# A graph-attention and expert kernel: the order of TensorE's work in a step, routing at a step's end, index loads ahead, early copies, a ring of eight

**Profile.** One profiled execution on the slowest core, in us unless ns is written; L12 is line 12 of the kernel. 1 busy time (PEld: TensorE's weight loads), 2 busy tenths in 40 slices (PEclk: granted clock), 3 DMA queues, 4 the chain that ended last, 5 costly groups with the idle time before them and its releaser, 6 DMA issues. The chain is left out here.

```text
span 2657.8 us, 63611 instructions
## 1 busy us (share of the span) xinstructions
PE 2079.7 (78%) x16766; PEld 1597.1 (60%) x16767; DVE 1712.4 (64%) x5628; ACT 1043.2 (39%) x3237; POOL 1784.7 (67%) x1823
## 2 busy tenths in 40 slices
PE   5547777788778788888888888888887866888886
PEld 4435555555556565666666666666666655676675
DVE  5545556566666676667677777787778775564432
ACT  3522323333333333333343434444555433454342
POOL 1167777777777777777777777777765546666654
PEclk9767788888888898989899999999988987898998
DMA  4574443444443444444444444444432354554554
GB/s 158 174 184 109 109 108 108 109 109 109 108 108 108 108 109 109 109 108 109 108 109 109 109 109 108 109 109 109 116 108 79 84 147 126 122 123 92 103 97 56
DMA packets 163839, 297.98 MB, mean 112 GB/s; under 512 B 40896, under 2 KB 102558, under 8 KB 163680
## 3 DMA queue, kind: packets, MB, share of 16 engines
q0 software_dynamic: 96384, 238.69, 35.7%
q1 hardware_dynamic: 53760, 52.01, 6.6%
q10 hardware_dynamic: 13568, 5.85, 0.8%
HBM read 250.47 MB, written 47.53 MB: 112 GB/s over the span
## 5 line engine op out<-in xcount | busy, mean ns | idle before, releaser
L801 POOL DMA_INDIRECT arena<-node_rows,column_data x1568 | 1484.8, 947 | 566.4 <-issue 473.4
L1236 PE MATMUL bank<-arena 128*128 128x260 f32 x3904 | 1080.7, 426 | 9.2 <-DVE arena L1799 8.5
L1236 PEld LDWEIGHTS bank<-arena 128*128 128x128 f32 x3904 | 800.1, 214 | 207.5 <-DVE arena L1799 71.8
L1799 DVE SCALAR_TENSOR_TENSOR arena<-bank,arena 128x512 f32<-128x512 f32 x976 | 663.3, 682 | 0.7 <-issue 0.7
L1766 DVE TENSOR_TENSOR_SCAN scan_ring<-flag_ring,bank 32x128 f32<-32x128 f32 x244 | 99.5, 408 | 480.2 <-PE bank L1289 455.5
L1754 DVE TENSOR_TENSOR arena<-bank,col_ring 128x512 f32<-128x512 f32 x488 | 325.9, 668 | 17.2 <-ACT col_ring L916 17.2
L1019 ACT ACTIVATE arena<-bank 128x1024 bf16<-128x1024 bf16 x244 | 249.7, 1023 | 220.8 <-PE bank L1261 220.8
L1012 ACT ACTIVATE acc<-acc,keep x976 | 260.6, 338 | 176.2 <-DVE acc L1834 108.5
L929 ACT ACTIVATE score_ring<-arena 128x32 f32 x244 | 63.0, 258 | 563.5 <-SPq L661 458.6
L833 POOL DMA_INDIRECT out_dram<-arena x108 | 179.1, 1658 | 146.9 <-DVE arena L1935 73.3
L1261 PE MATMUL bank<-ident_b,arena 128*128 128x128 bf16 x1952 | 212.0, 238 | 83.3 <-DVE arena L1754 79.0
(11 more groups left out here) (278 smaller groups left out, 2132.6 us busy)
## 6 DMA issues: line engine op xcount, KB each, us to landing
arena<-node_rows,column_data POOLq DMA_INDIRECT x1568
arena<-slot_rows SPq DMA_DIRECT2D x54, 260.0 KB, 2.8
node_rows<-acc SPq DMA_DIRECT2D x7, 910.0 KB, 10.4
arena<-in_x SPq DMA_DIRECT2D x7, 768.0 KB, 4.8
out_dram<-acc SPq DMA_DIRECT2D x7, 768.0 KB
ew<-in_L_ffn_expert_w SPq DMA_DIRECT2D x18, 256.0 KB
flag_rows<-ew SPq DMA_DIRECT2D x8, 512.0 KB, 8.3
flag_ring<-flag_rows ACTq DMA_DIRECT2D x244, 16.0 KB
```

The lines of the kernel that those rows point to most:

```text
L801: pool.indirect_dma_start(raw(g % SLOTS)[:, j * ROW:(j + 1) * ROW], None, node_rows, bass.IndirectOffsetOnAxis(ap=idx_tab[:, g * TILES + j ...
L1236: last = pe.matmul(bank[6 + v % 2][:, 0:ROW], onehot32(v)[:, j * P:(j + 1) * P], weighted(v)[:, j * ROW:(j + 1) * ROW], start=(j == 0), st ...
L1799: dve.scalar_tensor_tensor(parts[:, q, 0:HEAD_DIM], weight[:, q, :].to_broadcast([P, 2 * HEADS, HEAD_DIM]), CAP, rows[:, q, 0:HEAD_DIM], A ...
```

**Starting point.**

| what | value |
|---|---|
| time, median of 3 runs | 2654.54 us (2654.4 to 2662.72) |
| the profiled execution: its own time, and its span | 2659.52 us, 2657.8 us |
| TensorE, VectorE, ScalarE, GpSimd busy | 78%, 64%, 39%, 67% |
| granted TensorE clock, mean | 0.89 of full speed |
| last sum of a step added on VectorE | 2186.5 us |
| last add to the output issued | 2648.2 us |

**Task.**

```python
x = x + gnn(layernorm(x), src, dst)
#   e   = leaky_relu(alpha_s[src] + alpha_d[dst]);  m = segment_max(e, dst)
#   ex  = exp(e - m[dst]);  s = segment_sum(ex, dst)
#   out = segment_sum(h[src] * (ex / s[dst]), dst) + bias
x = x + ffn(layernorm(x))
#   router: softmax(relu(f @ w1 + b1) @ w2 + b2), top 2, softmax of the two
#   expert: relu(f @ W1[e] + b1[e]) -> relu(. @ W2[e] + b2[e]) -> . @ W3[e] + b3[e]
#   the two experts' outputs are summed with the routing weights
```

**Change tried.**

- TensorE: the first four tiles' sums now stand ahead of the expansion of maxima and the turning of scores, the last four behind it (it was six and two), and the routing's matmuls stand at the end of a step in place of ahead of its sums.
- VectorE: from step 204 on, the window and slot of the next step are loaded into registers in the middle of the step.
- The routed rows of blocks 1 and 2 are written by ScalarE in the last steps (into the gather slots, as these fall free) and no longer behind them; the names of block 1 are written by VectorE in step 244.
- The steps end at 246 instead of 251: what is left of block 2's routing is done among the first tiles' work.
- Tiles: names and gates stand in a ring of 8 and no longer of 4. The four later blocks begin two tiles later and need one tile less; their scatters come two tiles later.

```diff
-LAST_STAGE, SPACING = 12, 7
+LAST_STAGE, SPACING = 11, 7
+RING = 8
+AGAIN_AT = {STEPS - 2: (1, range(0, 3)), STEPS - 1: (1, range(3, BW)), STEPS: (2, range(0, 3)), STEPS + 1: (2, range(3, BW))}
 def first_tile_of(b):
-    return SPACING * (b - ROUTED_FIRST) - 5
+    return SPACING * (b - ROUTED_FIRST) - 3
-        yn = [column_data[...]] + [arena[:, 3 * BN + i * YN:3 * BN + (i + 1) * YN] for i in range(3)]
+        yn = [column_data[...]] + [raw((NG + i) % SLOTS)[:, 0:YN] for i in range(3)]
...
# GpSimd: which pairs of scatters come ahead of add_tile(j)
-                for at in range(0 if j == 0 else j + EARLY, j + EARLY + 1):    # EARLY = 3
+            def pairs_at(j):
+                if j == 0:
+                    return range(0, 4)
+                if j < 4:
+                    return range(j + 3, j + 4)
+                return range(j + 1, j + 2) if j >= 6 else ()
...
# ScalarE, end of a step's routing
+                if k in AGAIN_AT:
+                    b, windows = AGAIN_AT[k]
+                    act.wait_ge(msg_set, 4 * (NG - SLOTS + b + NW - 1))
+                    for t in windows:
+                        normal_row(b, t, yn_row(b, t)).then_inc(yn_again, 1)
...
# ScalarE, behind the steps
-            for b in range(1, ROUTED_FIRST):
-                for t in range(BW):
-                    normal_row(b, t, yn_row(b, t)).then_inc(yn_again, 1)
...
# TensorE, a step
-                    if type(it) is int:
-                        route_pe(k)
-                    for part in range(3):
+                    for part in range(2):
                         pe.wait_ge(msg_set, k * 4 + (part - 3))
                         sum_rows(range(part * 2, part * 2 + 2))
...
                 if on(-1):
+                    pe.wait_ge(msg_set, k * 4 - 1)
+                    sum_rows(range(4, 6))
                     pe.wait_ge(msg_set, k * 4)
                     sum_rows(range(6, 8)).then_inc(agg_ps, 1)
-                if type(it) is int and not on(-1):
+                if type(it) is int:
                     route_pe(k)
...
# VectorE, a step: behind the second of four weightings
+                if type(it) is int and k >= LAST_LOOPED:
+                    if on(1):
+                        ahead["window", k + 1] = window_of(it, u + 1)
+                    if on(0):
+                        ahead["slot", k + 1] = slot_of(it, u)
...
# VectorE, names and gates of a tile
-                if j >= 4:
-                    dve.wait_ge(joined, 32 * (j - 3))
+                if j >= RING:
+                    dve.wait_ge(joined, 32 * (j - RING + 1))
...
# VectorE, behind the steps
+            LEFT = ROUTED_FIRST - 1
+            first_layer(0)
+            gates_dve(LEFT)
+            dve.wait_ge(r_set, turned(STEPS + 2))
+            place_dve(LEFT, bank[1][:, 428:512])
+            name_rows(LEFT).then_inc(yn_named, 1)
+            first_layer(1)
+            take_weights(0, w2_now, ew2, h2_ps, w2_set)
+            meta_dve(0)
```

More of the change, by code:

```diff
@@ L83 @@
 assert all(NG - 1 + (b + 1) * BW - 1 < LAST_LOOPED + ROUTE_SPACING * b - 2 for b in range(ROUTED_FIRST))
-ROUTE_END = LAST_LOOPED + ROUTE_SPACING * (ROUTED_FIRST - 1) + ROUTE_LAST
 TURN_0 = 8
+AGAIN_AT = {STEPS - 2: (1, range(0, 3)), STEPS - 1: (1, range(3, BW)), STEPS: (2, range(0, 3)), STEPS + 1: (2, range(3, BW))}
 SCALED_AT = {1: (0, 1, 2), 2: (3, 4), 3: (5, 6)}
@@ L451, in gnn_moe_program @@
         YN = BW * RW
-        ynt, rht = arena[:, 0:2 * BN], arena[:, 2 * BN:3 * BN]
-        yn = [column_data[:, LIST * 2 * TILES - YN:LIST * 2 * TILES]] + [arena[:, 3 * BN + i * YN:3 * BN + (i + 1) * YN] for i in range(3)]
-        at = [3 * BN + 3 * YN]
+        yn = [column_data[:, LIST * 2 * TILES - YN:LIST * 2 * TILES]] + [raw((NG + i) % SLOTS)[:, 0:YN] for i in range(3)]
+        at = [raw_at + 3 * RAW]
+        assert NG % SLOTS == 0
         def yn_of(b):
@@ L466, in late @@
             return arena[:, at[0] - cols:at[0]]
+        ynt, rht = late(2 * BN), late(BN)
         xg = [late(2 * RW) for _ in (0, 1)]
@@ L470, in gnn_moe_program @@
         og = [late(2 * TT) for _ in range(3)]
-        gate_of = [late(2) for _ in range(4)]
-        name_of = [late(2).bitcast(i32) for _ in range(4)]
+        gate_of = [late(2) for _ in range(RING)]
+        name_of = [late(2).bitcast(i32) for _ in range(RING)]
         xrow = ew3[:, 0:BW * DIM]
@@ L832, in add_tile @@
                 for s in range(2):
-                    pool.indirect_dma_start(out, bass.IndirectOffsetOnAxis(ap=name_of[j % 4][:, s:s + 1], axis=0),
+                    pool.indirect_dma_start(out, bass.IndirectOffsetOnAxis(ap=name_of[j % RING][:, s:s + 1], axis=0),
                                             og[j % 3][:, s * DIM:(s + 1) * DIM], None, compute_op=ALU.add).then_inc(joined, 16)
@@ L837, in _ @@
             scatter_rows(1, range(2 * BW))
-            EARLY = 3
+            def pairs_at(j):
[4 more added lines that the diff above has]
+                return range(j + 1, j + 2) if j >= 6 else ()
             for j in range(NT):
-                for at in range(0 if j == 0 else j + EARLY, j + EARLY + 1):
+                for at in pairs_at(j):
                     b, n = 2 + at // BW, 2 * (at % BW)
@@ L858, in iterate @@
                     body(it, u, lambda off: True)
-            for k in range(LAST_IT * UNROLL, max(STEPS + 2, ROUTE_END + 1)):
+            for k in range(LAST_IT * UNROLL, STEPS + 2):
                 body(k // UNROLL, k % UNROLL, lambda off: 0 <= k + off < STEPS)
@@ L959, in route_act @@
             def route_act(k):
-                for b, o in routed_at(k):
+                for b, o in routed_at(k - 1):
                     if 0 <= o - TURN_0 <= BW:
-                        act.wait_ge(r_ps, turned(k) + 1)
+                        act.wait_ge(r_ps, turned(k - 1) + 1)
                         if o - TURN_0 < BW:
@@ L1085, in gate_bias @@
                     act.activation(gated_bias[j % 2][:, s * DIM:(s + 1) * DIM], eb3[:, bass.ds(e * DIM, DIM)], ACT.Copy,
-                                   scale=gate_of[j % 4][:, s:s + 1]).then_inc(bias_set, 1)
+                                   scale=gate_of[j % RING][:, s:s + 1]).then_inc(bias_set, 1)
             for k in range(first_tile_of(ROUTED_FIRST), NT):
@@ L1094, in _ @@
                 for b, s in stages(k):
+                    if s == 4:
+                        turn_act(b, (0, 1))
                     if s == 5:
-                        turn_act(b, (0, 1))
+                        turn_act(b, (2, 3))
                     if s == 6:
-                        turn_act(b, (2, 3))
-                    if s == 7:
                         router_act(b)
@@ L1106, in _ @@
                 for b, s in stages(k):
+                    if s == 1:
+                        std_act(b)
                     if s == 2:
-                        std_act(b)
-                    if s == 3:
                         norm_act(b)
-                    if s == 8:
+                    if s == 7:
                         softmax_act(b)
@@ L1205, in route_pe @@
                         pe.wait_ge(logits_read, b)
-                    if b and o == TURN_0 + 6:
+                    if b and o == TURN_0 + 5:
                         pe.wait_ge(ranks_read, b)
@@ L1355, in _ @@
                 for b, s in stages(k):
+                    if s == 4:
+                        turn_pe(b, (0, 1))
                     if s == 5:
-                        turn_pe(b, (0, 1))
+                        turn_pe(b, (2, 3))
                     if s == 6:
-                        turn_pe(b, (2, 3))
+                        router_pe(b)
                     if s == 7:
-                        router_pe(b)
-                    if s == 8:
                         logits_pe(b)
-                    if s == 10:
+                    if s == 9:
                         rank_pe(b)
@@ L1725, in route_dve @@
                     if o == 23:
-                        dve.wait_ge(r_set, turned(k + 1))
+                        dve.wait_ge(r_set, turned(k))
                         place_dve(b, bank[1][:, 428:512])
@@ L1731, in route_dve @@
                             lists_dve(i, o - 24)
-            wreg = {}
+            wreg, ahead = {}, {}
             def window_of(it, u):
@@ L1758, in dve_iter @@
                 if on(0):
-                    w = wreg[u] = window_of(it, u)
+                    w = wreg[u] = ahead["window", k] if type(it) is int and ("window", k) in ahead else window_of(it, u)
                 if on(-1):
-                    here = slot_of(it, u - 1)
+                    here = ahead["slot", k] if type(it) is int and ("slot", k) in ahead else slot_of(it, u - 1)
                     rows = raw_dyn(here).rearrange("p (r c) -> p r c", c=HC)
@@ L1827, in dve_iter @@
                 if on(-2):
-                    w2 = window_of(it + (u - 2) // UNROLL, (u - 2) % UNROLL) if u < 2 else wreg[u - 2]
```

(53 more changed lines are left out.)

**After the run.** The edit cost 1.1% of the run time.

| what | before | after |
|---|---|---|
| time, median | 2654.47 us | 2685.17 us |
| ratio to before, 95% interval | | 1.011, 1.0086 to 1.0134 |
| the profiled execution's span | 2657.8 us | 2684.8 us |
| last sum of a step added | 2186.5 us | 2177.0 us |
| from there to the first add to the output | 49.7 us | 39.2 us |

The kernel became 1.1% slower. The last three rows of the table say where: the steps ended 9.5 us earlier, the tiles' start came another 10.5 us nearer, and the tiles themselves took 46.2 us longer, which makes 26.2 us between the two last adds.

What follows compares the result with a forecast made beforehand. GpSimd's gathers were taken to bound the kernel up to about 1850 us, the steps from step 204 on. Savings of 25 (late steps), 11 (block 1's scatter) and 12 us (ring) sum to 48: 2654 to 2606 us, range 2578 to 2636.

Steps and rivals of the forecast that it cites:

- the rival, The strongest other way: Tiles and steps: full TensorE gives routing steps nothing, later scatters cost some 5 us at five block boundaries; 2665 us, slower 0.06.
- The gathers set the pace up to about 1850 us: Steps before 204: GpSimd's gathers set the pace, so the new order of sums gains nothing for some 200 of 244 steps.
- A late step goes from 8.66 to 8.0 us: Steps from 204 on: shorter way to the next scan gains 0.65 us a step, 25 us over the last 38.
- the third pair of sums: Late steps, TensorE: these sums ahead of the turned scores fall away from the way to the next scan, 0.93 us.
- TensorE's routing still stands ahead of the next turning: Late steps: TensorE is nearly full, its routing still precedes the next scan's turning; a reason the step's savings don't add up.
- Block 1's scatter starts earlier: Behind the steps: with copies and names made in the last steps, GpSimd's scatter starts when step 244 ends, 11 us earlier.
- The ring of eight: Names and gates: it takes away VectorE's 27.6 us of waits for landed adds, of which 12 us were counted.

**Why the prediction was wrong.**

The forecast was 2606 us, 48 us less; the kernel took 2685 us, 31 us more. The step that failed is a term put at nothing without a reason: the sum counted the tiles' phase as unchanged but for gains, though the change takes a stage out of the routing that runs between the tiles and moves scatters back; only the rival had a price for late scatters. From the first add to the output to the last this phase grew by 46.2 us (412.0 to 458.2 us), and that is the main cause. Two parts of it are shown. VectorE waited 37.2 us in four waits for an exponential that ScalarE does last in the same iteration, and so wrote four tiles' outputs 20.5 us later, in all, than TensorE had them; with the exponential moved to the head of ScalarE's iteration, and nothing else, the kernel took 2663.9 us, 21 us less. The scatters that come two tiles later held up the loads of tiles 37 and 43; one tile earlier, and nothing else, gave 2674.4 us, 11 us less. Both together gave 2654.3 us, the time of before. On top of that, about half of the gain in the steps was eaten by the new order of sums itself: with the old order put back beside these two edits the kernel took 0.995 of the time before.

- *The gathers set the pace up to about 1850 us, so the new order of sums is worth nothing there.* Right. GpSimd's gathers waited for nothing but their issue 1554 times in either kernel. (Of the 13 waits for a slot, which the prediction calls late, two with 9.7 us lie at the start, before 184 us.)
- *A late step goes from 8.66 to 8.0 us, 25 us in all.* Too much by 15: it went to 8.35 us, and the steps ended 9.5 us earlier. With six of eight sums ahead of the expansion of maxima again, as before, and the rest of the steps as changed, they ended 20.4 to 26.6 us earlier than before in three traces. So the rest of the change in the steps, with the register loads ahead and the routing at the step's end, brought about what I had counted; neither was run alone. The term that failed is that of the third pair of sums, which was to fall away from the way to the next scan and save up to 0.93 us a step. It fell away from the scan's wait (11.0 to 5.1 us over some 38 steps) and came back one handover later: four sums (1.92 us) now stand on TensorE between the turned (transposed) scores and the turned scan, for which VectorE waited 25.4 us in place of 7.7 us. The new order (four sums ahead and four behind) cost some 13 us. I had written that TensorE's routing still stands ahead of the next turning, and didn't add the moved sums to it.
- *Block 1's scatter starts earlier, 11 us.* The first add to the output came 10.5 us nearer to the steps' end, as counted. The scatter itself began ahead of the steps' end, at 2175.6 us, as it needs only the names and copies of the last steps. That this is worth 10 us at the end isn't shown: no run puts the copies back, and even with both tile edits the last add lies 471.2 us behind the steps' last sum, against 461.7 us before.
- *The ring of eight brings 12 us.* Wrong. VectorE's 27.6 us of waits went away, but they were slack: with the exponential moved, the scatters earlier and the old order of sums, a ring of four took 2641.1 us and a ring of eight 2643.4 us, though VectorE waited 12.1 us for landed adds again.
- *What was missing.* The sum had no term for the routing's stages between the tiles, though the diff takes one out (LAST_STAGE 12 to 11) and moves ScalarE's and VectorE's parts against each other. An exponential at ScalarE's stage 9 with its user at VectorE's stage 10 became a pair in one stage, with the giver last in its order and the taker ahead of a tile's output. Four blocks went through that. It could be read in the whole diff beside the order of ScalarE's loop.
- *The strongest other way: a full TensorE that gives the steps nothing, and tiles that wait some 5 us at each of five borders for late scatters, 2665 us.* Half true. The steps did gain 9.5 us, and what held VectorE up was the order of TensorE's sums: with the old order they gained 20 us and more. The late scatters cost 11 us, most of it ahead of two tiles. The larger cause, the exponential, is not in it; slower had a chance of 0.06, and it came for the most part by a way that neither side had.

Open: with both tile edits (the exponential moved and the scatters earlier) the first add to the last still take 431.6 us, and 428.3 us with the old order of sums too, against 412.0 us. Some 10 us of that are the earlier first add; counted from the steps' last sum to the last add it is 471.2 and 467.6 us, against 461.7 us, so 6 to 10 us are left. Three candidates were not told apart. The scatters still stand a tile later than before: the tiles' loads waited 26.6 us for them with both edits, 15.2 us before. A block's work lies in fewer iterations. And TensorE's mean granted clock between 2240 and 2640 us was 0.94 before, 0.87 in the changed kernel and 0.90 with both edits; the matmuls of the experts' first two layers took 215.8, 223.5 and 223.7 us. The low clock follows TensorE's waits for rows, as shown at the end, so it is in part their consequence.

**What to carry to other kernels.**

When a software pipeline loses a stage, list every pair of giver and taker on different engines and look where each stands inside its own iteration: a pair that falls into one iteration waits for everything that the giver does ahead of it. When work is moved from ahead of one handover to behind it, look at the next handover on the same engine, since the wait goes there. An idle time counts only from the moment when the work behind it could have begun: here 20.5 of 37.2 us. Where what follows has slack of its own, it may be worth nothing: the 27.6 us of waits that the ring of eight took away didn't show in the time.

**What the runs showed of the hardware.**

TensorE's mean granted clock rose in the part of the steps that the gathers pace, with no change of time. Between 1600 and 1800 us, the kernel before and then the changed one (the eighth column):

```profile
1600.00:1800.00 200.00, 172.70 (x1682) 129.36 (x1681) 156.38 (x505) 83.31 (x280) 151.27 (x161) 0.97 0.40 109
```

```profile
1600.00:1800.00 200.00, 175.58 (x1661) 125.68 (x1659) 154.98 (x496) 82.35 (x277) 151.27 (x161) 1.00 0.41 109
```

In either, GpSimd issued 161 gathers there. With six sums first again, and nothing else changed, the clock of this stretch was 0.97 once more; in the other runs it was 1.00 with the half split and 0.98 with six sums first. The order of the same matmuls within a step moved TensorE's mean clock from 0.97 to 1.00, the whole stretch at 2.4 GHz, where before some of it ran at 1.2 GHz; and here a faster TensorE was worth nothing.

Among the tiles the clock does cost time, behind each longer stand. The expert matmuls of one iteration of the changed kernel, behind 10.02 us without a matmul, and two iterations on, behind 0.22 us:

```profile
2534.37 5.18 PE L1362 MATMUL bank<-arena,column_data 128*128 128x256 f32 x16
...
2547.61 3.62 PE L1362 MATMUL bank<-arena,column_data 128*128 128x256 f32 x16
```

The granted clock from 2534.4 to 2537.8 us was 0.54, close to the level of 1.2 GHz; from 2547 to 2553 us it was 1.00, 2.4 GHz. So a wait of TensorE here cost its own length and some 1.6 us behind it.
